# Attention steps without maxima in pairs of heads over four score banks, and half of the features turned within the last group

### Which function is being tuned?

```python
# layer 0: x + _L0_attn_ref(xn, ...) + _L0_ffn_ref(xn, ...), with xn = _layernorm(x)

def _L1_attn_ref(x, w_qkv, b_qkv, w_o, b_o):          # EMBED_DIM 256, 16 heads of 16
    qkv = jnp.einsum('bsd,ed->bse', x, w_qkv) + b_qkv
    qkv = qkv.reshape(B, S, 3, NUM_HEADS, HEAD_DIM)
    qkv = jnp.transpose(qkv, (2, 0, 3, 1, 4))
    q, k, v = (qkv[0], qkv[1], qkv[2])
    scores = jnp.einsum('bhqd,bhkd->bhqk', q, k) / math.sqrt(HEAD_DIM)
    probs = jax.nn.softmax(scores, axis=-1)
    out = jnp.einsum('bhqk,bhkd->bhqd', probs, v)
    out = jnp.transpose(out, (0, 2, 1, 3)).reshape(B, S, D)
    return jnp.einsum('bsd,ed->bse', out, w_o) + b_o

# layer 1, on x of shape (4, 1024, 256), float32:
xn = _layernorm(x)
x = x + _L1_attn_ref(xn, ...) + _L1_ffn_ref(xn, ...)   # _L1_ffn_ref: 8 routed experts, top 2, and a shared one
```

### What was edited?

`LEAD` goes from 3 to 4. Steps from number `PAIRED` = 21 on take their scores in pairs of heads: two score products into two neighbouring banks, one signal, one exponential over 128 x 1024; the pairs go round two pairs of banks (0, 1 and 2, 3). Steps before that keep their single blocks on three banks. The late gate and up products move from banks 3 and 4 to banks 4 and 5. The first half of the features (heads of groups 0 and 1) is turned in step 2 of the last group; its copy and its low part are made there too. The other half stays in the tail.

```diff
--- before.py
+++ after.py
@@ -1218,7 +1218,7 @@
 HU = HG * QT * 2
 HM = HU // 2
 PER_STEP = HU // STEPS
-LEAD = 3
+LEAD = 4
 ROWS = 6 * HD
 
 SLOTS = ((0, 0), (1, 0), (2, 0), (0, 1), (1, 1), (0, 2))
@@ -1237,6 +1237,10 @@
 ORDER1 = list(range(CX, CX + SHARED)) + list(range(CX)) + list(range(CX + SHARED, C1))
 EARLY = SHARED + CX
 FILLS = (5, 6, 7, 8)
+PAIR = 2
+PAIRED = (NHG - 1) * STEPS - LEAD + 1
+SINGLE_BANKS = 3
+FEATURES_AT = 2
 GU_RING, DN_RING = 2, 3
 QKV_ORDER = [slice(n * D, (n + 1) * D) for n in (1, 2, 0)]
 
@@ -1322,7 +1326,7 @@
 
     def banks(i):
 
-        return ((2, 3), (0, 1))[i % 2] if i < EARLY else (3, 4)
+        return ((2, 3), (0, 1))[i % 2] if i < EARLY else (4, 5)
 
     def max_bank(g, u):
         return 3 + (g * HU + u) % 3
@@ -1372,12 +1376,15 @@
         SPARE.append(("turn", g - 1))
         if g < NHG - 1:
             SPARE.append(("maxima", g + 1))
+    SPARE.append(("features", 0))
     SPARE.append(("turn", NHG - 1))
     number = {task: n for n, task in enumerate(SPARE)}
 
     def tasks_at(hg, s):
         if s == 0 and hg:
             yield "turn", hg - 1
+        if s == FEATURES_AT and hg == NHG - 1:
+            yield "features", 0
         if s == STEPS - LEAD and hg < NHG - 1:
             yield "maxima", hg + 1
 
@@ -1386,6 +1393,27 @@
         ahead, u = divmod(PER_STEP * (s + LEAD), HU)
         g = hg + 1 + ahead
         return [(g, u + i) for i in range(PER_STEP)] if g < NHG else []
+
+    last_single = {n % SINGLE_BANKS: n + 1 for n in range(HG * PAIRED - SINGLE_BANKS, HG * PAIRED)}
+    single_left = {b: max(last_single.get(b, 0), last_single.get(b + 1, 0)) for b in (0, PAIR)}
+    pair_banks = sorted(single_left, key=single_left.get)
+
+    def blocks_at(t):
+
+        return HG if t < PAIRED else PAIR
+
+    def blocks_to(t, j):
+
+        return HG * min(t, PAIRED) + PAIR * max(t - PAIRED, 0) + j
+
+    def score_place(t, j):
+
+        if t < PAIRED:
+            n = HG * t + j
+            return j, 1, n % SINGLE_BANKS, n - SINGLE_BANKS + 1
+        m = PAIR * (t - PAIRED) + j
+        bank = pair_banks[m % 2]
+        return PAIR * j, PAIR, bank, HG * PAIRED + m - 1 if m >= 2 else single_left[bank]
 
     @block.sync
     def _(sp):
@@ -1647,10 +1675,14 @@
                 pe.wait_ge(qk_in[hg], 2 * len(SLOTS) * 16)
                 pe.wait_ge(ones_ok, hg + 1)
                 pe.wait_ge(m_in, (hg + 1) * 16)
-            n = (hg * STEPS + s) * HG + j
-            wait(pe, exp_ok, n - 2)
-            pe.matmul(ps[:, n % 3, :], k_stack[hg][0:ROWS + PART, j, s * P:(s + 1) * P],
-                      q_stack[hg][0:ROWS + PART, j, :], start=True, stop=True).then_inc(scores_ps, 1)
+            head, heads, bank, left = score_place(hg * STEPS + s, j)
+            wait(pe, exp_ok, left)
+            if (hg * STEPS + s, j) == (PAIRED, 0):
+                wait(pe, reduced, (NHG - 1) * HU - SECOND_AHEAD)
+            for n in range(heads):
+                ins = pe.matmul(ps[:, bank + n, :], k_stack[hg][0:ROWS + PART, head + n, s * P:(s + 1) * P],
+                                q_stack[hg][0:ROWS + PART, head + n, :], start=True, stop=True)
+            ins.then_inc(scores_ps, 1)
 
         def max_block(g, u):
             j, qt, kh = unit(u)
@@ -1664,7 +1696,7 @@
             t = hg * STEPS + s
             if s == 0:
                 wait(pe, o_out, hg)
-            pe.wait_ge(exp_ok, HG * (t + 1))
+            pe.wait_ge(exp_ok, blocks_to(t + 1, 0))
             for j in range(HG):
                 h = hg * HG + j
                 ins = pe.matmul(o_ps[32 * j:32 * j + VW, :], v_sb[:, s, h, :], probs[:, s % 2, j, :],
@@ -1677,6 +1709,9 @@
                 pe.wait_ge(o_out, arg + 1)
                 for t in range(QT):
                     ins = pe.transpose(spare[:, t * P:(t + 1) * P], o_sb[:, t * P:(t + 1) * P], ident[:])
+            elif task == "features":
+                attention_features(arg)
+                return
             else:
                 pe.wait_ge(split_ok, arg + 1)
                 ins = turned_maxima(spare)
@@ -1686,10 +1721,13 @@
 
             for t in range(QT):
                 ins = pe.transpose(ps[:, 7 - k, t * P:(t + 1) * P], att[:, t, k * P:(k + 1) * P], ident[:])
-            ins.then_inc(feature_ps, 1)
+            ins.then_inc(spare_ps if k == 0 else feature_ps, 1)
 
         def project(o, k):
-            pe.wait_ge(feature_lo, k + 1)
+            if k:
+                pe.wait_ge(feature_lo, 1)
+            else:
+                pe.wait_ge(spare_done, number["features", 0] + 1)
             for j in (2 * o, 2 * o + 1):
                 t, dst = slice(j * P, (j + 1) * P), acc(EARLY, j)
                 pe.matmul(dst, at_hi[:, k, t], wo_hi[:, k, :], start=(j % 2 == 0 and k == 0), stop=False,
@@ -1765,7 +1803,7 @@
         for hg in range(NHG):
             for s in range(STEPS):
                 units = max_units(hg, s)
-                for j in range(HG):
+                for j in range(blocks_at(hg * STEPS + s + 1)):
                     if s < STEPS - 1:
                         score_block(hg, s + 1, j)
                     elif hg < NHG - 1:
@@ -1778,13 +1816,11 @@
                 if hg == NHG - 1 and s < 2 * KD:
 
                     wait(pe, w_lo_ok, C1)
-                    wait(pe, reduced, (NHG - 1) * HU - SECOND_AHEAD)
                     gate_or_up(EARLY, s // KD, s % KD)
 
         spare_task("turn", NHG - 1)
         pe.wait_ge(turn_done, 1)
-        for k in range(KD):
-            attention_features(k)
+        attention_features(1)
         pe.wait_ge(wo_lo_ok, 1)
         for o in range(QT // 2):
             project(o, 0)
@@ -1840,10 +1876,11 @@
 
         def exponentials(hg, s):
             t = hg * STEPS + s
-            for j in range(HG):
-                act.wait_ge(scores_ps, HG * t + j + 1)
+            for j in range(blocks_at(t)):
+                head, heads, bank, _ = score_place(t, j)
+                act.wait_ge(scores_ps, blocks_to(t, j) + 1)
                 wait(act, pv_ok, t - 1)
-                act.activation(probs[:, s % 2, j, :], ps[:, (HG * t + j) % 3, :], ACT.Exp,
+                act.activation(probs[:, s % 2, head:head + heads, :], ps[:, bank:bank + heads, :], ACT.Exp,
                                scale=1.0 / HD ** 0.5).then_inc(exp_ok, 1)
 
         def take_out(hg):
@@ -1914,13 +1951,14 @@
                 exponentials(hg, s)
                 if s == 0 and hg:
                     take_out(hg - 1)
+                if s == FEATURES_AT + 1 and hg == NHG - 1:
+                    act.wait_ge(spare_ps, number["features", 0] + 1)
+                    act.activation(at_hi[:, 0, :], spare, ACT.Copy).then_inc(feature_hi, 1)
                 if s == STEPS - LEAD + 1 and hg < NHG - 1:
                     maxima_out(hg + 1)
         take_out(NHG - 1)
         silu_of(EARLY)
         act.wait_ge(feature_ps, 1)
-        act.activation(at_hi[:, 0, :], ps[:, 7, :], ACT.Copy).then_inc(feature_hi, 1)
-        act.wait_ge(feature_ps, 2)
         act.activation(at_hi[:, 1, :], ps[:, 6, :], ACT.Copy).then_inc(feature_hi, 1)
         hidden_high(EARLY)
 
@@ -2052,6 +2090,10 @@
             dve.tensor_tensor(dst.rearrange("p t (j d) -> p t j d", j=HG), src[:, :, :, 0:HD],
                               inv[:].rearrange("p t (j o) -> p t j o", o=1).broadcast_to([P, QT, HG, HD]),
                               ALU.mult).then_inc(turn_done if g == NHG - 1 else spare_done, 1)
+
+        def feature_rest(k, done):
+            dve.wait_ge(feature_hi, k + 1)
+            dve.tensor_tensor(at_lo[:, k, :], ps[:, 7 - k, :], at_hi[:, k, :], ALU.subtract).then_inc(done, 1)
 
         def add_experts(sem_out, bank_of, each=None):
             for h in range(TT // 2):
@@ -2138,11 +2180,11 @@
                 for task, arg in tasks_at(hg, s):
                     if task == "turn":
                         normalise_outputs(arg)
+                    elif task == "features":
+                        feature_rest(arg, spare_done)
         normalise_outputs(NHG - 1)
         product(EARLY)
-        for k in range(KD):
-            dve.wait_ge(feature_hi, k + 1)
-            dve.tensor_tensor(at_lo[:, k, :], ps[:, 7 - k, :], at_hi[:, k, :], ALU.subtract).then_inc(feature_lo, 1)
+        feature_rest(1, feature_lo)
         f = features(EARLY)
         dve.wait_ge(hid_hi_ok, C1)
         dve.tensor_tensor(hid_lo[f, EARLY % 2, :], hid[f, EARLY % 2, :], hid_hi[f, EARLY % 2, :],
```

### What does the profiler show before the change?

How to read it: one execution, slowest core, us unless ns; L and a number is a source line. 1 busy time by engine, 2 the same in 40 slices (tenths; PEclk the granted TensorE clock), 3 DMA queues, 4 the chain that set the end, 5 groups by cost and what they waited for, 6 DMA issues and landing times.

```text
span 352.6 us, 5430 instructions; the slowest of 8 cores (350.2 to 352.6 us)
## 1 busy us (share of the span) xinstructions
PE 309.5 (88%) x1943; PEld 188.0 (53%) x1943; DVE 253.3 (72%) x398; ACT 197.1 (56%) x350; POOL 145.5 (41%) x142
## 2 busy tenths in 40 slices
PE   2297999999789997879878999998999999988966
PEld 0033466667458886768666787775232333222226
DVE  2666889999998798674857777876988888810032
ACT  3299985432544237476743334334878777777770
POOL 0252226754778993136557899862010010010000
PEclk9999999999969999998989999999999999999998
DMA  5999700000069000185599900000000000000001
GB/s 111 195 135 201 172 0 2 2 0 2 0 140 263 9 1 2 24 209 170 155 186 164 164 4 0 0 2 1 3 1 1 2 2 3 0 1 2 0 1 61
DMA packets 21334, 21.08 MB, mean 60 GB/s; under 512 B 3498, under 2 KB 18362, under 8 KB 21306
## 3 DMA queue, kind: packets, MB, share of 16 engines
q1 hardware_dynamic: 20874, 20.14, 25.9%
q0 software_dynamic: 432, 0.58, 1.9%
HBM read 18.36 MB, written 3.47 MB: 62 GB/s over the span
## 4 chain that ended last, share of the span: by engine, by line
PE 43%; DVE 9%; ACT 3%; issue 2%; DMA 1%; ACTq 0%; DVEq 0%
PE ps L1670 9%; PE ps L1652 8%; PE ps L1660 5%; PE ps L54 3%; PE ps L55 3%; PE ps L56 3%; PE ps L1582 2%; PE ps L1627 2%; PE ps L1629 2%; PE ps L1631 2%; ACT parts L1846 2%; DVE half_max L1952 1%; PE ps L1679 1%; DVE x_sb L1947 1%; DMA q_stack<-m_rows 1%
## 5 line engine op out<-in xcount | busy, mean ns | idle before, releaser
L1846 ACT ACTIVATE parts<-ps 128x512 f32<-128x512 f32 x128 | 65.8, 601 | 23.2 <-PE ps L1652 23.2
L2042 DVE TENSOR_REDUCE half_max<-ps 128x1 f32<-128x512 f32 x90 | 56.0, 682 | 8.2 <-PE ps L1660 8.0
L1652 PE MATMUL ps<-q_stack,k_stack 99*128 99x512 bf16 x128 | 45.3, 382 | 4.5 <-ACT parts L1846 3.2
L522 PE MATMUL ps<-mask,table 128*32 128x512 bf16 (+1 forms) x432 | 28.8, 387 | 11.5 <-DVE mask L965 11.3
L1952 DVE TENSOR_REDUCE half_max<-ps 128x1 f32<-128x512 f32 x38 | 26.1, 687 | 12.1 <-PE ps L1582 12.1
L1670 PE MATMUL ps<-parts,v_sb 128*32 128x512 f32 x256 | 34.1, 605 | 0.1
L1660 PE MATMUL ps<-k_stack,q_stack 96*128 96x512 bf16 x90 | 33.7, 380 | 0.4 <-DVE half_max L2042 0.4
L1652 PEld LDWEIGHTS ps<-q_stack,k_stack 99*128 99x128 bf16 x128 | 11.7, 97 | 39.1 <-ACT parts L1846 24.7
L965 DVE TENSOR_SCALAR mask<-region,entry 128x2048 bf16<-128x2048 bf16 (+1 forms) x36 | 26.8, 771 | 5.2 <-ACT region L760 4.4
L54 PE MATMUL ps<-xt_hi 128*128 128x512 f32 (+2 forms) x56 | 28.1, 502 | 1.1 <-DVE qkv L1973 1.1
L1489 POOL TENSOR_TENSOR m_parts<-neg_max,zeros 128x16 bf16<-128x16 f32 x4 | 0.9, 221 | 63.6 <-DVE neg_max L2038 63.6
(11 more groups left out here) (258 smaller groups left out, 808.6 us busy)
## 6 DMA issues: line engine op xcount, KB each, us to landing
k_stack<-k_parts SPq DMA_DIRECT2D x24, 128.0 KB, 4.5
k_parts<-parts SPq DMA_DIRECT2D x4, 384.0 KB, 2.7
q_stack<-q_parts SPq DMA_DIRECT2D x24, 64.0 KB, 4.6
region<-in_gate_w SPq DMA_DIRECT2D x2, 704.0 KB, 7.2
region<-in_up_w SPq DMA_DIRECT2D x2, 704.0 KB, 8.7
dn<-in_down_w SPq DMA_DIRECT2D x1, 1408.0 KB, 8.6
region<-in_idx SPq DMA_DIRECT2D x8, 128.0 KB, 6.0
x_sb<-in_x SPq DMA_DIRECT2D x2, 512.0 KB, 7.8
```

The source lines that it names most:

```text
L522: ins = pe.matmul(ps[b * LUT_ROWS:(b + 1) * LUT_ROWS, i % LOOK_BANKS, 0:cols], table[:, g, r, :], mask[:, n % MASKS, b, 0:cols], start=(g ...
L1652: pe.matmul(ps[:, n % 3, :], k_stack[hg][0:ROWS + PART, j, s * P:(s + 1) * P], q_stack[hg][0:ROWS + PART, j, :], start=True, stop=True).th ...
L1846: act.activation(probs[:, s % 2, j, :], ps[:, (HG * t + j) % 3, :], ACT.Exp, scale=1.0 / HD ** 0.5).then_inc(exp_ok, 1)
L2042: dve.tensor_reduce(half_max[:, g % 2, u:u + 1], ps[:, max_bank(g, u), :], AX.X, ALU.max, negate=True).then_inc(reduced, 1)
```

### How long did it take before?

| what | us |
|---|---|
| time before, median of 3 runs | 354.79 (354.3 to 355.15) |
| the profiled execution, its own time | 354.31 |
| span of its slowest core (core 0) | 352.6 |
| TensorE busy | 309.5 (88%) |
| VectorE busy | 253.3 (72%) |
| ScalarE busy | 197.1 (56%) |
| exponentials, 128 of them | 65.8, mean 0.601 |
| score products, 128 of them | 45.3, mean 0.382 |
| weighted values, 256 passes | 34.1 |
| maxima within the attention, 90 reductions | 56.0, mean 0.682 |

### What did the forecast say?

Neither engine was taken as full: steps without maxima were a loop of TensorE and ScalarE through three banks. Steps -3.5, earlier projection -1.6, extra maxima +2.1 summed to -3.0 us, so 351.7 us, range 349.6 to 353.7.

### Faster or slower?

Change in run time: -1.4%.

The changed kernel took 349.66 us (median of 4 runs, 348.59 to 350.88) and the kernel before 354.55 beside it: a ratio of 0.9862, 95% interval 0.9826 to 0.9898, or 4.9 us less (3.6 to 6.2). Its profiled execution took 350.88 us, with a span of 349.1 us on its slowest core, core 5. It was the slowest of the four, and core 5 came to the part that the change touches at 235.7 us, where the slowest core before (core 0) came to it at 234.3 us: so the two spans, 352.6 and 349.1 us, are only 3.5 us apart.

The account below looks back on a forecast made before the run.

Parts of the forecast that it names:

- A plain step: Attention steps without maxima: with pairs over four banks, a two-step loop of TensorE and ScalarE gives 2.15 us, 0.25 less.
- one with a gate or up pass: Attention steps that also carry a gate or up pass (0.79 us): bound by TensorE at about 2.7 us instead of 3.19.
- The feared case: Steps without maxima: the long exponential keeps them at 2.40 us, extra maxima delay first steps; about 355.8 us; slower: 0.06.
- The early transposes in the last group: Last group of the attention: four transposes moved there from the tail, taken as costing 0.6 us of the steps' saving.
- A long exponential: ScalarE, steps without maxima: one exponential of 1,024 columns takes 1.12 us, with 0.97 between two starts.
- Four more units with maxima ahead of the attention: Ahead of the attention, VectorE setting the pace at 2.48 us for four: LEAD 4 adds 2.1 us on the path.
- The wait for the transfer of the row maxima: Steps from 306.2 to 338.8 us: the wait for the shifted row maxima's transfer goes, 0.5 us of the 3.5 saved.
- With half of the features ready: Tail: projection starts at about 341.65 instead of 343.24, 1.6 us saved.
- And then it takes as long as before: Output projection in the tail: the sum counts only its earlier start, with no term for its own length.

### Why the prediction came out as it did

The kernel got 4.9 us faster (354.55 to 349.66); 3.0 was forecast, 351.7 us, with a range from 349.6 to 353.7; the time stayed inside it by 0.06 us, and that is luck: terms of the sum were off, most of them to the same side. **The main cause is the fourth score bank in the steps without maxima**, where the changed kernel takes its scores two by two into two pairs of banks instead of one by one into three. With single blocks over three banks and the rest of the change in place, the stretch from the last product with maxima to the end of the last weighted values took 33.42 us instead of 30.06 and the kernel 353.0 us. With single blocks over four banks it took 29.37 us and the kernel 348.3. So it is not the halved number of exponentials that pays, but that no score waits any more for an exponential of its own step. The second gain is behind the last step: the output projection starts 1.74 us sooner, and runs at the full clock on all eight cores, where on four of them the clock had fallen to half for a part of it. Against both stand 1.85 us for four more units of maxima ahead of the attention.

Point by point, along the slowest core's chain:

- *A plain step (no maxima, no gate or up pass) falls from 2.40 to 2.15 us, one with a gate or up pass from 3.19 to 2.7.* The mechanism was right: TensorE sets the pace, save in every other step, where the second pair waits for an exponential of the step before. The feared case, in which that wait keeps the steps at 2.40, did not come. Measured: 1.97 and 2.20 in turns, 2.09 in the mean, and 2.75 (321.05 to 323.80). (TensorE's own 4 x 0.22 + 0.10 + 0.99 was written as about 1.95; it adds up to the 1.97 that was measured.) From the weighted values of the last step that has maxima in both kernels (the 20th of 32) to the end of the last ones it took 33.66 us before (305.18 to 338.84) and 29.76 after (307.84 to 337.60): 3.9 us less, where the forecast had 3.5. The early transposes in the last group cost 0.40 us of that, not 0.6.
- *A long exponential takes 1.12 us, two start 0.97 apart.* A size that was off: 1.94 us for two, that is 0.92 apart and 1.02 for one. The forecast took a copy of that width (1.14 us) whose scale was read from a tile, while the exponential's is a constant. The Trainium skill, "ScalarE: Activation LUTs", section "What ACT_TABLE_LOAD costs", puts 186 ns + 0.833 ns a column on an instruction with constant scale and bias, 93 ns more on each operand read from a tile, and an overlap of 93 ns; an estimate from that page is 1.04 us for this exponential and 0.95 for the pitch. The trace agrees to within 0.03 us, with 1.02 and 0.92.
- *Four more units with maxima ahead of the attention cost 2.1 us.* Measured 1.85 to the first score (11.07 to 12.92 us after the first whole maxima), and nothing behind it: 0.25 too much.
- *The wait for the transfer of the row maxima, which the longer lead takes away, is worth 0.5, once.* Too little. That one wait was 0.46 us. The transfer also came late at the two switches of group before that: a first score after it waited 0.23 us for it (at 291.43), and those two steps took 0.2 to 0.3 us more than after the change, 0.5 together, which the sum left out. The longer lead, looked at by itself, is worth about 0.6 us by the stages: with a lead of 3 and the rest of the change the kernel took 350.5 us, and the last group's first scores waited 1.18 us.
- *With half of the features ready, the projection starts 1.6 us sooner.* Right in mechanism and nearly in size: 4.40 us after the last weighted values before, 2.66 now, so 1.74.
- *And then it takes as long as before.* This was the step that failed, and it was silent: the sum took nothing for the pace of the projection. The profile before had it, with a granted clock of 0.84 on average over the last 10.6 us, and 0.55 from 343.2 to 347.0 us on core 0. From the first projection to the last addition core 0 needed 6.77 us and now needs 5.52, 1.25 less; cores that had kept their clock before needed 5.27, and give 0.25 back; a part of it is a wait for the second half of the features (at 341.91 its products start 0.27 us after the ones ahead of them, where the pace is 0.12). With both halves back in the tail, three of eight cores had the 6.77 us again and the kernel took 351.4. In the four kernels that turn half of the features early, none of 32 cores had it. With products nobody reads in TensorE's idle stretches ahead of the late projection none of eight had it either, but that run came on another chip. So the early features bring the clock back; that the idle time ahead of the projection is what counts fits all of this, and the last run alone bears on it directly.

The terms as measured come to -3.9 - 0.6 (the two earlier switches, and 0.1 in the first steps) + 1.85 - 1.74 - 1.25 = -5.6 us up to the last addition, for a core that had lost its clock before (-4.1 for the others). That is more than the 4.9 of the timing, yet within its interval of 3.6 to 6.2. One thing goes the other way: the output's transfer, from the last addition to the end of the span, took 2.6 to 2.8 us on every core before, and 3.4 to 4.0 on four of eight after. The same showed with single blocks over three banks (four cores) and with the lead of 3 (five over 3.0), but not with single blocks over four banks or with the features in the tail. Why is open; nothing was run on it.

### What carries over to other kernels?

- Where two engines hand banks to each other, write down which release each write waits for. A wait for the reader's work on the *same* round (the fourth score on three banks) puts the reader's latency into every round; one bank more took it out here (2.40 to 1.96 us a step), and no instruction had to become wider. Try the bank before the wider instruction.
- Work moved out of a tail can be worth more than its own length: here the projection started 1.74 us sooner, and on four of eight cores it also took 1.25 us less, since the clock no longer fell. Look at the granted clock of the tail on every core, not on one, before costing it.
- When steps get shorter, look again at every transfer that is started a fixed number of steps ahead. With the lead left at 3, the wait for it grew from 0.46 to 1.18 us.

### What did the runs show of the hardware?

- The clock fell to half in a stretch without any single long pause. In the kernel with the pairs of scores and both halves of the features in the tail, TensorE idled about 0.8 us before the turn of the outputs, 0.8 before the features and 1.1 before the projection, all of it within 4.4 us and with only transposes in between, and on three of eight cores the granted clock fell to its 1.2 GHz level as the projection began. With one pause less and the two of 0.8 us left, 2.66 us in all (the changed kernel and three others), no core of 32 fell. Whether it is the pauses alone, or whether the transposes between them count as idle too, no run separates. Only some cores fell, though their stages from the first whole maxima on were equal to some hundredths of a microsecond, so that this part of the schedule doesn't decide it alone. The Trainium skill, "TensorE: Matmul & The Clock Gate", section "Why this matters for your kernels", advises against long idle gaps between bursts of products. Each single gap here (at most 1.1 us) was shorter than those it warns of, and the clock fell all the same; where the two differ, the measurement decides.
- The same kernel can get less clock on another chip: the kernel before took 366.8 us there instead of 354.3. The profile of the kernel with the filled tail shows a granted clock of about 0.8 there on all eight cores from about 107 to 270 us, over 40% of the span, while the last steps of the attention took the same 29.7 us as on the first chip. It is no fixed property of that chip: in one execution of the same kernel there, two cores had a mean clock of 0.98 and spans of 346 and 347 us beside six at 0.89 to 0.91 and 357 to 360 us.
